# Prologue and first turn in another order, and skip products first in every turn, in a Mamba-like block with an MLP

**Profile.** One profiled execution on the slowest core, in us unless ns is written; L12 is line 12 of the kernel. 1 busy time (PEld: TensorE's weight loads), 2 busy tenths in 40 slices (PEclk: granted clock), 3 DMA queues, 4 the chain that ended last, 5 costly groups with the idle time before them and its releaser, 6 DMA issues.

```text
span 325.6 us, 9422 instructions
## 1 busy us (share of the span) xinstructions
PE 291.6 (90%) x3903; PEld 211.9 (65%) x3903; DVE 256.1 (79%) x627; ACT 190.4 (58%) x350; POOL 191.0 (59%) x165
## 2 busy tenths in 40 slices
PE   2299865979999999999999999999999999988984
PEld 2145423567768776777767876787687768764774
DVE  4481388979888988898889988989889887798941
ACT  0662397519764777557854886488548765574110
POOL 1000316432999279944997399929991999179201
PEclk9755599799999999999999999999999999999996
DMA  7400140012201330123011311132012301230101
GB/s 186 123 1 0 27 105 0 0 36 67 67 0 35 81 84 2 35 59 86 24 32 42 85 41 34 34 84 49 2 35 60 74 0 35 52 81 2 35 2 41
DMA packets 19464, 14.99 MB, mean 46 GB/s; under 512 B 5108, under 2 KB 15192, under 8 KB 19416
## 3 DMA queue, kind: packets, MB, share of 16 engines
q1 hardware_dynamic: 17208, 13.83, 16.4%
q10 hardware_dynamic: 2208, 0.49, 0.8%
HBM read 3.83 MB, written 2.10 MB: 18 GB/s over the span
## 4 chain that ended last, share of the span: by engine, by line
PE 65%; DVE 13%; POOL 7%; ACT 5%; issue 5%; DMA 2%; SPq 1%; DVEq 0%; ACTq 0%; POOLq 0%
PE bank L1546 11%; PE bank L1598 7%; PE bank L1599 7%; PE bank L1609 4%; PE bank L1649 4%; PE bank L1656 3%; PE bank L1619 3%; PE bank L1729 3%; PE bank L1700 3%; PE bank L1685 3%; PE bank L1629 2%; ACT z L1140 2%; PE bank L1572 2%; POOL btmp L1390 2%; PE bank L1587 1%
## 5 line engine op out<-in xcount | busy, mean ns | idle before, releaser
L1386 POOL TENSOR_TENSOR btmp<-cims,X 128x512 f32<-128x512 f32 x15 | 19.1, 1272 | 57.9 <-ACT X L1157 57.3
L1598 PE MATMUL bank<-h0h,W 128*128 128x512 f16 x128 | 49.5, 387 | 3.8 <-DVE h1l L836 2.0
L1546 PE MATMUL bank<-XW,xh 128*128 128x256 f16 x256 | 49.8, 291 | 0.0
L1599 PE MATMUL bank<-h0l,W 128*128 128x512 f16 x128 | 49.5, 387 | 0.0
L1546 PE MATMUL bank<-XW,xl 128*128 128x256 f16 x128 | 37.3, 291 | 0.0
L1190 ACT ACTIVATE h1h<-bank 128x512 f16<-128x512 f32 x32 | 18.9, 593 | 25.1 <-PE bank L1599 25.1
L1360 POOL TENSOR_TENSOR xd<-x,dt 128x1024 f32<-128x1024 f32 x8 | 15.2, 1902 | 28.7 <-ACT x L1101 28.1
L1546 PEld LDWEIGHTS bank<-XW,xh 128*128 128x128 f16 x256 | 26.6, 104 | 7.5 <-issue 2.6
L1146 ACT ACTIVATE tin<-bank,base 128x256 f32<-128x256 f32 x16 | 6.7, 471 | 35.6 <-PE bank L1572 35.5
L1598 PEld LDWEIGHTS bank<-h0h,W 128*128 128x128 f16 x128 | 13.7, 107 | 19.1 <-DVE h1l L836 3.0
L836 DVE SCALAR_TENSOR_TENSOR h1l<-bank,h1h 128x512 f16<-128x512 f32 x32 | 21.8, 685 | 5.1 <-ACT h1h L1190 5.0
(11 more groups left out here) (200 smaller groups left out, 851.3 us busy)
## 6 DMA issues: line engine op xcount, KB each, us to landing
xtok<-in_x SPq DMA_DIRECT2D x8, 256.0 KB, 3.4
cims<-bc SPq DMA_DIRECT2D x32, 64.0 KB, 2.1
cres<-bc SPq DMA_DIRECT2D x32, 64.0 KB, 2.4
bres<-bc SPq DMA_DIRECT2D x32, 64.0 KB, 2.1
bims<-bc SPq DMA_DIRECT2D x32, 64.0 KB, 2.1
out<-osb SPq DMA_DIRECT2D x7, 256.0 KB, 2.3
const<-constants SPq DMA_DIRECT2D x1, 512.0 KB, 7.4
KT<-in_in_proj_w ACTq DMA_DIRECT2D x1, 320.0 KB, 4.2
```

What stands on the lines that cost most here:

```text
L1386: P.tensor_tensor(btmp[1][:], b[:], f2, ALU.mult).then_inc(sig.sem, 1)
L1546: last = M.matmul(dst, tok(x, c, k), w[:, k, :], start=False, stop=True, skip_group_check=True)
L1598: M.matmul(banks[f][:], w, h0h[:, k, :], start=(k == 0), stop=False)
L1599: last = M.matmul(banks[f][:], w, h0l[:, k, :], start=False, stop=(k == MT - 1))
```

**Timings so far.**

| what | value |
|---|---|
| median of three runs | 327.7 us (325.67 to 329.19) |
| the profiled execution | 327.39 us, its span 325.6 us |
| mean granted clock of TensorE | 0.944 |
| TensorE matmuls busy | 291.6 us, 90% |
| VectorE busy | 256.1 us, 79% |
| ScalarE busy | 190.4 us, 58% |
| GpSimd busy | 191.0 us, 59% |

**Task.**

```python
# x: (8, 512, 128); per sequence of 512 tokens, 4 heads, 32 complex states a head
xn = _layernorm(x)
zxbcdt = xn @ in_proj_w.T                      # 256 z, 256 x, 64 B, 64 C, 4 dt
dt = softplus(zxbcdt[..., -4:] + dt_bias)
xBC = silu(causal conv of 4 taps over x, B, C, plus conv_b)
theta = clip(theta_base + tanh(xn @ theta_w1) @ theta_w2)
log_z = complex(-(lambda_base + viscosity_eta * theta**2) * dt, theta * dt)
# scan over chunks: S = exp(cumlog) * S_before + sum A * B * (x * dt); y = real(C * S)
y = y + x * D                                  # the skip
g = rms_norm(y * silu(z)) * norm_w
h = xn through three layers of +1/-1 weights (256x512, 512x512, 512x128), relu between
out = x + g @ out_proj_w.T + h
```

**Change tried.** In the prologue, the products of the high halves of x are issued ahead of the low halves and of the rows of small parameters; the bias goes in as a float16 matmul of 33 rows; ScalarE loads its table of exponentials with a dummy operation at the start; the layer normalisation of sequence 1 moves ahead; some loads and weight preparations move behind. In turn 0 the MLP takes more banks, the z products and others change places, and GpSimd makes all products of B and K. In the middle turns the skip products of all four chunks are issued first, the transposes of K's third chunk go to another bank, and VectorE makes one of the four products of B and K.

```diff
@@ loads
                 for dst, src in out_proj_loads:
                     sp.dma_start(dst, src).then_inc(out_proj_in, 16)
+                load(1, 1, 1, None)
                 for dst, src in mlp_loads:
                     sp.dma_start(dst, src).then_inc(mlp_in, 16)
...
-                load(1, 1, 1, None)
@@ row_loads (lam, eta and conv_bias are in late_loads after the change)
-            (conv_bias[:], row_all(a["conv_b"], INNER)),
+            (cb_row[:], a["conv_b"][0:INNER].rearrange("(o c) -> o c", o=1)),
...
-            (lam[:], a["lambda_base"].rearrange("h (k o) -> (h k) o", o=1)),
-            (eta[:], a["viscosity_eta"].rearrange("h (k o) -> (h k) o", o=1)),
@@ VectorE
+            def k_re_times_b(n):
+                v.wait_ge(b_in.sem, b_in.done(n))
+                v.wait_ge(s_bk.sem, s_bk.at(n, 0))
+                V.tensor_tensor(subs(tmpb), subs(Kre), view(bims, 0, 128, SUB - 1, [[SUB, NSUB], [0, SUB]]),
+                                ALU.mult).then_inc(s_kb, 1)
@@ VectorE, pipelined
                 final(n - 1, pq, stored)
+                k_re_times_b(n)
                 h1_low(n, 2)
@@ VectorE, first_turn
-                early_layernorm(n + 1)
                 thetas(n)
-                phases(n, lows)
-                exponents(n, True)
-                xn_low(n + 1)
+                phases(n)
+                for f in range(MT):
+                    h0_low(n, f)
                 rotated_im(n)
+                xn_low(n + 1)
+                v.wait_ge(s_xl.sem, s_xl.done(n + 1))
+                exponents(n, True)
+                h1_low(n, 0)
                 decayed(n, 0)
+                h1_low(n, 1)
                 decayed(n, 1)
-                h1_low(n, 0)
-                b_times_rotated_im(n)
-                h1_low(n, 1)
                 dt_input(n + 1)
+                h1_low(n, 2)
                 dt_steps(n + 1)
-                h1_low(n, 2)
                 h1_low(n, 3)
                 decayed(n, 2)
                 bc_taps(n + 1)
                 add_mlp(n, n % XBUFS)
-                b_and_k_im(n)
@@ VectorE, prologue: these stand ahead of the wait for rows_in now
+            early_layernorm(1)
+            for k in range(TAPS):
+                low(XW[0][:, k, :], XW[1][:, k, :], tap_bank[k][:, 0:INNER], k + 1)
+            low(DTW[0][:], DTW[1][:], bank[5][:, 0:HEADS], TAPS + 1)
+            xn_low(0)
+            low(BCW[0][:], BCW[1][:], tap_bank[0][:, INNER:INNER + 128], TAPS + 2)
+            low(ZW[0][:], ZW[1][:], bank[4][:, 0:INNER], TAPS + 3)
             v.wait_ge(rows_in, 16 * len(row_loads))
...
+            pair(CB[0:1, :], CB[BLK:BLK + 1, :], cb_row[:], BIAS_SCALE)
+            dt_input(0)
@@ ScalarE, prologue and first_turn
+            A.activation(table[:], halfpi[:], ACT.Exp)
             normalised(0, 0)
...
-                silu_x(n, p, 0)
                 silu_x(n, p, 1)
-                dt_repeated(n)
-                theta_input(n)
                 silu_bc(n, True)
+                mlp_high(a_h0, t_h0, h0h, n, range(MT), MLP0_FIRST)
                 silu_z(n, p)
+                xn_t(n + 1)
+                trig(n)
...
@@ GpSimd
+            def b_and_k_rest(n):
+                P.tensor_tensor(subs(btmp[0]), subs(Kim), view(bres, 0, 128, SUB - 1, [[SUB, NSUB], [0, SUB]]),
+                                ALU.mult).then_inc(s_bk.sem, 1)
+                g.wait_ge(s_bk.sem, s_bk.at(n, 4))
+                g.wait_ge(s_kb, n)
+                P.tensor_tensor(Bim[:], btmp[0][:], tmpb[:], ALU.subtract).then_inc(s_bk.sem, 2)
...
                 if first:
                     c_rotated(n, True, (s_rim.sem, s_rim.done(0)))
-                    b_times_rotated(n, True, (s_im.sem, s_im.at(0, 3)))
-                    b_and_k(n, s_kq, 0, True, (s_im.sem, s_im.done(0)))
+                    b_times_rotated(n)
+                    b_and_k(n, s_kq, 0)
+                    b_and_k(n, s_kq, 1)
...
                     b_and_k(n, s_kq, 0)
-                    b_and_k(n, s_kq, 1)
+                    b_and_k_rest(n)
@@ TensorE, bias of x
-                    M.matmul(dst, scale_row[:], conv_bias[0:1, :], start=True, stop=True)
+                    last = M.matmul(bank[6 + half][:, INNER * c:INNER * c + INNER], biasrow[:], CB[:], start=False, stop=True,
+                                    skip_group_check=True)
@@ TensorE, back of the middle turns
                     k_transposes((0, 1), bank[0])
-                    y_wait(b, True, n if has_front else b)
-                    k_transposes((2,), bank[5])
-                    within(1 - p, 0)
-                    skipped(1 - p, 0)
-                    within(1 - p, 1)
-                    skipped(1 - p, 1)
+                    k_transposes((2,), bank[1])
+                    pe.wait_ge(a_silu.sem, a_silu.done(n))
+                    for c in range(NCH):
+                        skipped(1 - p, c, True)
                     pe.wait_ge(a_kt.sem, a_kt.done(b))
+                    pe.wait_ge(s_xd.sem, s_xd.done(b))
+                    pe.wait_ge(s_g[True].sem, s_g[True].at(b, 3))
                     new_states(1 - p)
-                    for c in (2, 3):
-                        within(1 - p, c)
-                        skipped(1 - p, c)
+                    y_wait(b, True, n)
+                    for c in range(NCH):
+                        within(1 - p, c, False)
@@ TensorE, turn 0
-                    mlp0(n, range(MT))
-                    mlp1(n, (0, 1))
+                    mlp0(n, range(MT), MLP0_FIRST)
+                    z_products(n)
                     xn_transposed(n + 1, True)
+                    mlp1(n, (0,), MLP1_FIRST)
+                    mlp1(n, (1,), MLP1_FIRST)
+                    x_products(n + 1, 1)
+                    mlp1(n, (2,), MLP1_FIRST)
                     dt_products(n + 1)
-                    x_products(n + 1, 1)
                     bc_products(n + 1)
-                    mlp1(n, (2, 3))
+                    mlp1(n, (3,), MLP1_FIRST)
                     x_products(n + 1, 0)
@@ TensorE, prologue
             xn_transposed(0, True)
-            pe.wait_ge(set_dve, SETUP_PROJECTIONS)
+            pe.wait_ge(a_xnT.sem, a_xnT.done(0))
+            pe.wait_ge(set_act, TAPS)
+            first_x_high(0)
+            pe.wait_ge(set_dve, SETUP_DT)
             dt_products(0)
+            first_x_high(1)
+            pe.wait_ge(set_dve, SETUP_BC)
             bc_products(0)
+            pe.wait_ge(set_dve, SETUP_ROWS)
             lora1(0, True)
-            x_products(0, 1)
-            x_products(0, 0)
+            first_x_rest(1, (0, 1))
             pe.wait_ge(late_in, 16 * len(late_loads))
+            lora2(0)
+            first_x_rest(0, (0, 1))
+            dt_spread(0)
             pe.wait_ge(tables, 16)
-            pe.wait_ge(set_dve, SETUP)
-            pe.wait_ge(set_act, SETUP_SCALARE)
```

More of the change, by code:

```diff
@@ L55 @@
 ROUND = 1.5 * 2.0 ** 23
-SETUP_PROJECTIONS = 37
-SETUP = 40
+SETUP_MEMSETS = 9
+SETUP_SCALED = SETUP_MEMSETS + 2 * TAPS
+SETUP_DT = SETUP_SCALED + TAPS + 1
+SETUP_BC = SETUP_DT + 1
+SETUP_ROWS = SETUP_BC + 7
+SETUP_MLP = SETUP_ROWS + 7
+SETUP = SETUP_MLP + 6
+BIAS_SCALE = 64.0
 SETUP_SCALARE = 15
-SETUP_TAPS = 35
 TURN = 6.2831850
@@ L148, in build @@
         conv_bias = sb("conv_bias", [128, INNER])
+        cb_row = sb("cb_row", [1, INNER])
         cb_col = sb("cb_col", [128, 1])
@@ L184, in build @@
         carrier = sb("carrier", [128, 2])
-        scale_row = sb("scale_row", [1, 128])
+        CB = sb("CB", [BLK + 1, INNER], F16)
+        biasrow = sb("biasrow", [BLK + 1, 128], F16)
+        table = sb("table", [128, 1])
         xtok = [sb(f"xtok{p}", [128, NCH, D]) for p in range(XBUFS)]
@@ L334, in build @@
         s_rim = signal("C_rotated_imaginary", 3)
-        s_im = signal("imaginary_halves", 6)
+        s_uim = signal("U_imaginary_half", 3)
+        s_im = signal("B_K_imaginary_half", 3)
+        s_kb = sem("K_real_times_B")
         s_rot = signal("C_rotated", 6)
@@ L402, in build @@
             (cb_col[:], col(a["conv_b"][INNER:INNER + 128])),
+            (lam[:], a["lambda_base"].rearrange("h (k o) -> (h k) o", o=1)),
+            (eta[:], a["viscosity_eta"].rearrange("h (k o) -> (h k) o", o=1)),
             (normw[:], a["norm_w"].rearrange("(t p) -> p t", p=128)),
             (skip[:], row_all(a["D"], HEADS)),
+            (conv_bias[:], row_all(a["conv_b"], INNER)),
         ]
@@ L411, in build, with mlp0_banks, mlp1_banks, xn_bank @@
         MLP_BANKS = [bank[4], bank[5], bank[4], bank[5]]
+        MLP0_FIRST = [bank[4], bank[5], bank[0], bank[1]]
+        MLP1_FIRST = [bank[5], bank[4], bank[6], bank[5]]
         MLP0_LAST = [bank[4], bank[5], bank[2], bank[6]]
         MLP1_LAST = [bank[4], bank[2], bank[6], bank[2]]
+        def mlp0_banks(n):
+            return MLP0_FIRST if is_first(n) else MLP0_LAST if is_last(n) else MLP_BANKS
+        def mlp1_banks(n):
+            return MLP1_FIRST if is_first(n) else MLP1_LAST if is_last(n) else MLP_BANKS
```

(132 more changed lines are left out.)

29 lines of the change are left out of this document (13 added, 16 removed).

**After the run.** New time over old: 0.9483, so faster.

| what | before | after |
|---|---|---|
| median | 327.7 us (325.67 to 329.19) | 309.53 us (309.28 to 311.79, five runs) |
| ratio to before | | 0.9483, 95% interval 0.9442 to 0.9525 |
| profiled execution, its span | 327.39 us, 325.6 us | 311.79 us, 309.9 us |
| mean granted clock of TensorE | 0.944 | 0.973 |
| VectorE busy | 256.1 us, 79% | 256.5 us, 83% |

On a second chip the same kernel took 309.26 us beside 326.94 us, ratio 0.9482 (0.9449 to 0.9515). The profiled execution of the changed kernel was the slowest of its five. In the experiments, four kernels ran beside 14 runs of the kernel before on one chip, and the ratios given for them compare with its three fastest runs alone, 319.89 to 323.88 us, not with the other 11, 326.10 to 332.72 us.

The account below looks back on a forecast made before the run. The prediction took the prologue as a chain through VectorE and half-clock TensorE, and the middle turns as bound by TensorE. Its terms, 3.7 + 5 + 1.5 + 2.2 + 1 = 13.4 us, taken from 327.7 gave 314.3 us, between 307 and 321.

Parts of the forecast that it names:

- Half clock taken as given: Prologue up to 35 us: TensorE works without a gap at granted clock 0.50, busy 15.40 us in a stretch of 15.40.
- The narrow bias: Prologue: four float32 bias matmuls at 1.15 us each become float16 ones of about 0.22 us, 3.7 us less.
- High products in the wait: Prologue: 16 high products of 0.22 us fill the wait for the rows, early table load advances the start; about 5 us less.
- The phases of turn 0: Turn 0 starts its phases sooner, as dt's spread no longer waits for the late preparations; 1.5 us less.
- B and K's halves to GpSimd: End of turn 0: VectorE's halves go to GpSimd, removing the wait before the first products across; 2.2 us less.
- The middle turns: Bound by TensorE, at most about 0.4 us a turn to regain; 1 us in all, as VectorE takes the product.
- The other side: Longer low clock in turn 0 loses earlier gain; VectorE's product costs 4.1 us over six middle turns: 331.8 us; slower, chance 0.02.

**Why the prediction was right in its direction and too small.**

**Main cause.** The forecast was 314.3 us, 13.4 us less than before, between 307 and 321 us. The kernel fell by 18.2 us, from 327.7 to 309.5 us, and most of it is the prologue: dt's spread, the last step ahead of turn 0's phases, ends at 24.71 us in place of 38.12 us, 13.4 us earlier. With prologue and turn 0 alone changed, the kernel took 312.6 us beside 327.0 us; with the middle turns alone changed, 324.6 us. Inside the prologue the largest part is TensorE's rate. Before, it stood idle for 5.3 us and then made the projections at a granted clock of 0.50, 1.2 of 2.4 GHz, in 21.0 us; now it makes them in 13.0 us at a mean of 0.87. With nothing changed in the kernel before but useless matmuls in its idle time, the same projections, float32 bias included, took 12.2 us, 8.9 us less; twelve x products took 1.42 us in place of 2.67 us, and dt's spread and the end of turn 0's MLP each came 6.5 us earlier. The other 4.5 us of the 13.4 (an estimate, 13.4 - 8.9) belong to the rest of the prologue's change: VectorE's preparations ahead of the small rows, the narrow bias, the order. They were not taken apart.

Two things about the rate stay open. The clock fell to 0.50 at 13.0 us even while the useless matmuls ran, and was back at 16.5 us; without them it fell at 12.7 us and stayed down until 39.9 us. So the filled wait did not prevent the half rate but ended it before the projections. And the timed gain of that filling is less sure than its trace: 5.5 us between the medians of all runs, none against the three fastest of 14 runs of the kernel before.

The Trainium skill (TensorE: Matmul & The Clock Gate, What's actually happening) describes a gate that sets TensorE's clock by how busy it has been lately. The filling's trace agrees, with 1.42 against 2.67 us. The kernel before does not: its half rate held through 19 us of work without a gap, and this measurement decides for this case.

**Half clock taken as given.** This is the step that failed. The prediction read that TensorE worked without a gap at a granted clock of 0.50, and priced all work of the changed prologue at that rate too (0.22 us for a product of 256 columns). In the changed prologue 32 of the 48 x products, those ahead of the LoRA products, followed each other at about 0.11 us. The prediction did not ask what the filled wait would do to the rate, though that wait and the half clock stood next to each other in its rows. So it gave the prologue 3.7 + 5 + 1.5 = 10.2 us where the traces show 13.4 us. That the time still fell within the range is in part luck: a gain that the sum does not name, the rate, made up for terms that were worth less than it said.

**The narrow bias, 3.7 us.** Mis-sized: the sum took all four bias matmuls to lie on the path. With the float32 bias put back into the changed kernel, it took 312.1 us beside 309.3 us: 2.8 us, of which the prologue shows 1.5 us, as only two of the four matmuls lie on the chain. These two did take 1.01 and 1.15 us, near the price assumed.

**High products in the wait, about 5 us.** The first product did start 5.4 us earlier, 11.70 against 17.08 us, but that order is worth little by itself: with these products held back until the rows had come, dt's spread started only 0.8 us later (24.95 against 24.11 us), as TensorE has 2.05 us of idle time behind them in the changed kernel. It was idle for 3.3 us there, and the half rate behind it lasted for some 5 us only. So the idle wait alone does not explain the long half rate of the kernel before, and which part of the change ended it was not isolated.

**The phases of turn 0, 1.5 us.** From the end of dt's spread to turn 0's last MLP product it was 27.43 us, and is 27.18 us in one trace of the changed kernel and 26.27 us in the other, at mean clocks of 0.90, 0.86 and 0.93. So this stretch gave 0.3 to 1.2 us, and what of it the new order brought was not measured apart.

**B and K's halves to GpSimd, 2.2 us.** Right. From the last MLP product to the first product across it was 6.09 us, with 2.2 us of waiting for GpSimd, and is 3.89 us in the trace where that product ran at full rate (5.15 us in the other, where it took 3.16 us). GpSimd had the room.

**The middle turns, 1 us.** The bound of about 0.4 us a turn was right and nearly all of it came: 33.82 us a turn against 34.2 us. Taking 1 us in all was too little for five such turns, which gave 1.5 us in one trace and 2.0 us with the middle turns alone changed. The cause is the transpose of K's third chunk, 0.41 us, which stood behind ScalarE's last silu and now stands ahead of it. VectorE's extra product held TensorE up in no turn with the middle turns alone changed; in the changed kernel TensorE waited for VectorE once in those five turns, 0.5 us, which is the difference between 2.0 and 1.5 us.

**The other side.** The prediction's way to a slower kernel was a clock that stays low for longer in turn 0, and a product of VectorE that holds up the low halves. The second did not come. Of the first a little did: in the changed kernel the MLP's products took 0.43 us in place of 0.22 us for 5 us from 32.18 us on, and a later group 3.16 us in place of 1.89 us. The kernel before has one such stretch in turn 0, of 3.4 us from 57.1 us on.

**What to carry to other kernels.**

When a stretch shows TensorE busy without a gap at half its clock, look at what it did just ahead: here useless work in an idle wait of 5.3 us took 8.9 of 21.0 us off the projections behind it, so the wait was worth more than its own length. Before you price moved work by rows of the old kernel, ask at which rate it will run in the new one. And work that is moved into a wait gains only what the next wait, here 2.05 us for VectorE, leaves over.

**What the runs showed of the hardware.**

The half rate need not end once TensorE is kept busy, and it can begin while it is. Before, 512-column products and 256-column products ran at half rate from 17.1 to 36.1 us with no gap; in the changed kernel with its high products held back, after an idle 3.3 us, it ended after some 5 us; with useless matmuls from 12.4 us on in the kernel before, the granted clock fell to 0.50 at 13.0 us and was back at 16.5 us, under one unbroken run of matmuls; in the changed kernel itself the MLP's products at 32.18 us, after an idle 4.0 us, took 0.43 us each for 5 us and 0.22 us behind. What decides the beginning and the length was not isolated.

The granted clock of the records can miss it. In the kernel with the middle turns alone changed, whose prologue is that of before, the x products took 2.67 us for twelve, as before, yet the records give the full clock (us, then busy us and number of PE, PEld, DVE, ACT and POOL, granted clock, DMA share, GB/s):

```profile
17.00:35.00 18.00, 18.00 (x79) 9.76 (x78) 7.42 (x33) 7.69 (x14) 0.00 (x0) 1.00 0.00 0
```

The same stretch of before has 79 matmuls too, busy for 17.92 us, and a clock of 0.50: the durations tell the rate, the clock column need not. The Trainium skill (TensorE: Matmul & The Clock Gate, Seeing it yourself) warns that the trace's events of this gate have been seen to be unreliable; these rows agree.
